# Attention: the softmax scale put on the queries at their bias, and the row maximum taken as its negative

## The edit

The scale of the softmax, so far applied in the exponential and in the negative maximum, is applied to the queries as they leave PSUM: the activation that adds their bias (line 373) gets it as its scale for the four query tiles, and the query columns of the bias are scaled once, ahead of the loop. The scores come out scaled, the exponential has no scale, and the reduction writes the negative of the maximum itself; the separate product, its wait, the tile `row_max` and the semaphore `max_done` are gone.

```diff
-        row_max, neg_max = sb("row_max", [P, 2, 4]), sb("neg_max", [P, 12, 4])
+        neg_max = sb("neg_max", [P, 12, 4])
...
             act.wait_ge(const_loaded, 16 * CONST_LOADS)
+            act.activation(bias_qk[:, 0:KT], bias_qk[:, 0:KT], ACT.Copy, scale=SCALE).then_inc(bias_scaled, 1)
             act.wait_ge(taps_stored, 32)
+            act.wait_ge(bias_scaled, 1)
...
                     ins = act.activation(probs[:, u % 2, cols], s_bank[u % 2][:, cols], ACT.Exp,
-                                         bias=neg_max[:, u, j:j + 1], scale=SCALE,
+                                         bias=neg_max[:, u, j:j + 1],
                                          accum_out=row_sum[:, qt, 4 * g + r:4 * g + r + 1])
...
                             ins = act.activation(q_rot[:, i % 2, m, :], bank[:, m * T:(m + 1) * T], ACT.Identity,
-                                                 bias=bias_qk[:, tile:tile + 1])
+                                                 bias=bias_qk[:, tile:tile + 1], scale=SCALE if tile < KT else 1.0)
...
                 dve.wait_ge(scores_done, b.n * 12 + (u + 1))
-                dve.tensor_reduce(row_max[:, u % 2, 0:nh], s_bank[u % 2][:].rearrange("p (h k) -> p h k", h=nh),
-                                  AX.X, ALU.max).then_inc(max_done, 1)
-                dve.wait_ge(max_done, b.n * 12 + (u + 1))
-                dve.tensor_scalar(neg_max[:, u, 0:nh], row_max[:, u % 2, 0:nh], -SCALE, None, ALU.mult).then_inc(neg_done, 1)
+                dve.tensor_reduce(neg_max[:, u, 0:nh], s_bank[u % 2][:].rearrange("p (h k) -> p h k", h=nh),
+                                  AX.X, ALU.max, negate=True).then_inc(neg_done, 1)
```

More of the change, by code:

```diff
@@ L175, in attention @@
         wo_done, res_biased, x_mid_done = sem("wo_done"), sem("res_biased"), sem("x_mid_done")
-        scores_done, max_done, neg_done, exp_done = sem("scores_done"), sem("max_done"), sem("neg_done"), sem("exp_done")
+        bias_scaled, scores_done, neg_done, exp_done = sem("bias_scaled"), sem("scores_done"), sem("neg_done"), sem("exp_done")
         pt_done, p_hi_done, p_lo_done, pv_done = sem("pt_done"), sem("p_hi_done"), sem("p_lo_done"), sem("pv_done")
```

## The program it belongs to

```python
qkv = x @ Wqkv.T + bqkv
q, k, v = jnp.split(qkv, 3, axis=-1)
q, k, v = (to_heads(q), to_heads(k), to_heads(v))
q = _rope(q)
k = _rope(k)
scale = 1.0 / jnp.sqrt(jnp.float32(HD))
att = jnp.einsum('bhqd,bhkd->bhqk', q, k) * scale
att = jnp.where(causal, att, -jnp.inf)
att = jax.nn.softmax(att, axis=-1)
y = jnp.einsum('bhqk,bhkd->bhqd', att, v)
```

## The kernel as it stood

| what | value |
|---|---|
| time, median of 3 runs | 2823.43 us (2819.05 to 2827.8) |
| the profiled execution | 2820.54 us, span 2818.8 us, granted clock 0.97 |
| busy share of the span | TensorE 94%, VectorE 51%, ScalarE 41%, GpSimd 30% |
| busy from 400 to 600 us (attention) | TensorE 191.39, VectorE 155.46, ScalarE 124.99, GpSimd 70.45 us |
| the last unit's line 447 in attention starts at | 848.3 us |

### Profiler output for the unedited kernel

The page is one execution under the profiler, slowest core; times in us unless marked ns, Lnnn a source line. Parts: engine busy times, 40 slices in busy tenths (PEclk is TensorE's granted clock), DMA queues, the critical chain, the costliest instruction groups (busy, mean ns, idle before and its releaser), DMA issues. The chain is left out here.

```text
span 2818.8 us, 44059 instructions
## 1 busy us (share of the span) xinstructions
PE 2638.2 (94%) x14984; PEld 2300.8 (82%) x14984; DVE 1435.6 (51%) x2819; ACT 1152.1 (41%) x2829; POOL 838.0 (30%) x770
## 2 busy tenths in 40 slices
PE   6999999999996888888699999999999999999998
PEld 5888888888885777777678888888888888888887
DVE  5777878778764999999732211222121221112211
ACT  4665666666654555555342222222222222222222
POOL 2433323333225999999400000000081000000000
PEclk8899999999977999999799999999999999999999
DMA  6464664646532444444343110111122111011100
GB/s 138 72 106 87 95 106 82 98 88 96 99 61 83 131 130 139 129 139 129 130 141 118 60 50 11 60 60 60 67 83 75 60 60 60 7 53 60 60 15 15
DMA packets 129943, 233.68 MB, mean 83 GB/s; under 512 B 12312, under 2 KB 20792, under 8 KB 129824
## 3 DMA queue, kind: packets, MB, share of 16 engines
q1 hardware_dynamic: 125104, 223.12, 32.9%
q0 software_dynamic: 2560, 8.39, 0.9%
q10 hardware_dynamic: 2160, 0.53, 0.1%
HBM read 131.18 MB, written 50.50 MB: 64 GB/s over the span
## 5 line engine op out<-in xcount | busy, mean ns | idle before, releaser
L1406 DVE TENSOR_TENSOR h_lo<-hid,h_hi 128x512 fp32r<-128x512 f32 x256 | 183.0, 715 | 1077.7 <-ACT h_hi L1340 1077.7
L1336 ACT ACTIVATE hid<-moe_bank,b_cols 128x512 f32<-128x512 f32 x256 | 176.6, 690 | 1023.4 <-PE moe_bank L748 1023.3
L746 PE MATMUL moe_bank<-z_hi,w_hi 128*128 128x512 f32 x1024 | 399.4, 390 | 2.8 <-DVE w_lo L1392 2.8
L746 PE MATMUL moe_bank<-w_hi,h_hi 128*128 128x512 f32 x1024 | 398.5, 389 | 1.3 <-DVE h_lo L1406 1.3
L747 PE MATMUL moe_bank<-z_lo,w_hi 128*128 128x512 f32 x1024 | 399.2, 390 | 0.0
L748 PE MATMUL moe_bank<-z_hi,w_lo 128*128 128x512 f32 x1024 | 399.1, 390 | 0.0
L748 PE MATMUL moe_bank<-w_hi,h_lo 128*128 128x512 f32 x1024 | 398.4, 389 | 0.0
L747 PE MATMUL moe_bank<-w_lo,h_hi 128*128 128x512 f32 x1024 | 398.3, 389 | 0.0
L746 PE MATMUL conv_bank<-kv_hi,taps_hi 128*128 128x320 f32 (+1 forms) x640 | 203.7, 318 | 45.1 <-DVE terms L1016 20.6
L334 ACT ACTIVATE probs<-attn_bank,neg_max 128x128 f32<-128x128 f32 (+1 forms) x512 | 209.6, 420 | 61.2 <-DVE neg_max L447 60.5
L746 PEld LDWEIGHTS moe_bank<-z_hi,w_hi 128*128 128x128 f32 x1024 | 192.8, 188 | 43.0 <-issue 2.9
(11 more groups left out here) (188 smaller groups left out, 5720.9 us busy)
## 6 DMA issues: line engine op xcount, KB each, us to landing
q_stack<-r_hi SPq DMA_DIRECT2D x64, 256.0 KB, 5.6
k_stack<-r_hi SPq DMA_DIRECT2D x64, 256.0 KB, 5.9
z_hi<-zT_d SPq DMA_DIRECT2D x16, 1024.0 KB, 7.4
z_lo<-zT_d SPq DMA_DIRECT2D x16, 1024.0 KB, 9.4
x_rows<-x_d SPq DMA_DIRECT2D x16, 1024.0 KB, 8.2
x_in<-in_x SPq DMA_DIRECT2D x16, 512.0 KB, 4.3
q_stack<-r_lo SPq DMA_DIRECT2D x32, 256.0 KB, 7.0
k_stack<-r_lo SPq DMA_DIRECT2D x32, 256.0 KB, 7.2
```

Source lines behind the costliest of these rows:

```text
L746: pe.matmul(out, lhs[0], rhs[0], start=first, stop=False)
L1336: act.activation(hid[:, j % 2, :], h_bank[j % 4][:], ACT.Gelu_apprx_tanh, bias=b1_cols[:, e, j:j + 1]).then_inc(h_bank_free, 1)
L1406: dve.tensor_tensor(h_lo[:, j % 2, :], hid[:, j % 2, :], h_hi[:, j % 2, :].bitcast(F32), ALU.subtract).then_inc(h_low, 1)
```

## On the chip

Run time stayed within half a per cent, down by 0.4%.

The changed kernel took 2810.47 us (median, 2806.06 to 2818.42) against 2823.43 us before: a ratio of 0.996, 95% interval 0.9947 to 0.9972. On another occasion, side by side on one chip, the same two kernels took 2813.12 and 2821.31 us: 0.9968, interval 0.9957 to 0.998. So the change is worth 8 to 13 us, 0.3 to 0.5%. The profiled execution of after took 2806.61 us, the second shortest of its seven, so its trace shows the change at its best.

What follows compares the result with a forecast made beforehand. TensorE was taken to bound attention, idle 32.8 us in 46 waits for ScalarE's exponentials. Saving 46 x 0.52 gives 24 us at most; two thirds to three quarters, 17 us, gives 2806 us, range 2796 to 2818.

Steps and rivals of the forecast that it cites:

- TensorE bounds attention, and the product stands in the chain that it waits for: In attention, TensorE idles 32.8 us in 46 waits for exponentials; the change takes one VectorE instruction per unit from that chain.
- The products are stretched while GpSimd multiplies in SBUF, and the reduction from PSUM is not: In attention, products of 0.17 us average 307 ns, held by GpSimd; the maximum read from PSUM keeps 690 ns.
- Seven tenths of TensorE's waits stand behind a stretched product: Of 46 waits in attention, seven tenths save 0.65 us, the rest 0.21 us: 24 us at most, 17 us expected.
- In some waits the eviction of the transposed probabilities then ends last: In attention, this and waits shorter than the saving leave two thirds to three quarters of 24 us, 17 us.
- The scale costs nothing: The scale rides in the query bias activation that is there anyway; one bias product at the start costs nothing visible.
- The strongest way to a slower kernel: In attention, the negating reduction takes a second pass of 0.69 us; 59 waits grow by 0.48 us, 28 us: 2851 us.

## Afterwards

### Why the time was right and its reasons only in part

The prediction was 2806 us, 17 us faster, in a range of 2796 to 2818 us. The measured time was 2810.47 us, 13 us faster, and in a second comparison 8 us faster, half of the forecast.

The main cause: the gain is that of taking the separate VectorE product out from between the maximum and the exponential; moving the scale gives none of it. With the scale on the queries and the product kept the kernel took 2821.3 us, as before (ratio 1.0); without the product 2813.1 us. Of these 8.2 us, 3.8 came when the product was only kept from being stretched behind GpSimd (an operand read from PSUM, 160 ns instead of 295, 2817.5 us). The other 4.4 came with the instruction itself. The 95% intervals are some 3 us to either side, so the split is rough.

- *TensorE bounds attention, and the product stands in the chain that it waits for.* Right. One product fewer took 8 us off; one more, hardly stretched itself (191 ns), added 18 us (2839.5 us) and raised TensorE's wait for the exponentials from 32.8 to 42.6 us. In a pair of traces with nearly the same granted clock (0.970 before, 0.969 after) TensorE was busy for 2638.2 and 2639.0 us, and the 6.5 us by which the changed kernel was shorter were all idle time of TensorE.
- *The products are stretched while GpSimd multiplies in SBUF, and the reduction from PSUM is not.* Right. All 51 products over 0.3 us in the trace of before end within 0.03 us of the end of a GpSimd operation, the negating reduction keeps 690 ns, and a product that reads PSUM is never stretched (164 ns at most). The Trainium skill ("SBUF — State Buffer", section "Who interferes with whom") says that a reduction never contends with GpSimd on trn2, while the product with a scalar can; the trace agrees, 690 ns for the reduction against a mean of 307 ns for a product of 0.17. As the reduction also reads PSUM, no run tells its kind from its operand.
- *Seven tenths of TensorE's waits stand behind a stretched product.* This step failed. No row was given for it; it is the mix of ScalarE's waits, of which 45 of 59 stand behind a stretched product. Of TensorE's 46 waits only 1 does. By unit (512 columns of scores, twelve to a sequence), TensorE waits for the exponentials ahead of units 0, 4 and 6, whose products take 0.17 us; the stretched ones are those of units 5, 7, 9 and 10. The term was to be 24 us at most, 17 us as likeliest. TensorE's wait for the exponentials fell by 3.6 us (32.8 to 29.2), in another trace of the changed kernel by 4.5 us (to 28.3); with the scale moved and the product kept it was 30.5 us in a kernel as slow as before, so even this fall is partly scatter.
- *In some waits the eviction of the transposed probabilities then ends last.* The wrong successor for the stretched units. ScalarE's wait for the maximum fell from 60.5 to 31.9 us, while its wait for GpSimd's rotation rose from 31.3 to 57.8 us: ScalarE works in order, the high part of the rotated tile stands ahead of the next exponentials, and GpSimd had not become faster.
- *The scale costs nothing.* Right: ratio 1.0 (0.9992 to 1.0009) with the scale alone.
- *The strongest way to a slower kernel, a second pass of the negating reduction, 28 us.* It did not come: the reduction takes 690 ns either way. (The 28 us counted ScalarE's 59 waits, where the main sum counted TensorE's 46.)
- *Left out of the sum: the granted clock, the share of its full 2.4 GHz that TensorE is given.* It is not constant in attention. In the trace of before, 8 of 12 sequences in the steady stretch have a piece at the lower level, 1.2 GHz, and take 50.8 us, the other four 48.9. With the scale moved and the product kept 7 of 12 have one, in two traces of the changed kernel 7 and 6; with a second product in the chain all 12. The mean clock of the executions rose from 0.9700 to 0.9714, some 8 us less at the lower level. Each of these us costs 0.46 to 0.49 us, going by a run with VectorE's work in another order whose clock was 0.958, and 0.2 us, going by a line through the 25 executions of before. So the clock may have brought 2 to 4 us of the 8.2, an estimate. The further 5 us of the first comparison lie within the spread of executions (the same changed kernel took 2806.1 us at 0.974 and 2818.4 us at 0.970).

So the time came out near the forecast in part by luck: a term about four times too large stood in for others that were missing, and the second comparison gave half of it. A longer chain and another order of the work did go with a lower clock (0.9673 and 0.959 in the mean); that the shorter chain raises it is not shown, as no run held the clock fixed and the trace with the product kept has 0.971. Nor is it settled how the stretched units act on TensorE. With the product put back into these four alone the kernel took 2817.7 us, with the product back in units 0, 4 and 6 alone 2815.8 us, where the loss is not clear of noise; so by the times the stretched units carry more than half of the gain, although TensorE has hardly a wait of its own ahead of them.

The largest wait, 1.4 us of about 2.1 in a sequence, isn't the softmax's at all: the maximum of unit 4 stands on VectorE behind the next sequence's statistics, which wait for their input. With the statistics one step later this wait was gone, but TensorE waited 31.5 us for the sum of the values (3.4 in the changed kernel), the clock fell to 0.958, and the kernel took 2854.4 us.

### What to carry to other kernels

Sort the waits of the engine that sets the time by the place in the schedule before you multiply: a wait of the engine in between, or a stretched instruction, need not be a wait of the last engine (here 45 of 59 stood behind a stretched product on ScalarE, 1 of 46 on TensorE), and an in-order engine soon finds something else to wait for. A tiny VectorE operation from SBUF to SBUF can cost several times its own length while GpSimd works in SBUF; fold it into its neighbour or let it read PSUM. A chain that is only just hidden behind TensorE can cost more when it grows than it gives back when it shrinks: here one product more cost 18 us, one fewer gave 8.

### What the runs showed of the hardware that was not expected

- With VectorE's statistics one step later TensorE's waits for ScalarE and VectorE were at most 2.1 us each in attention, and its idle time over the whole execution was 184.7 us against 177.3 and 173.3 us in the changed kernel. Yet the granted clock was 0.958 against 0.974 and 0.969, and the same matmuls kept it busy for 32 to 44 us longer.
- A product of 2 or 4 elements on a partition is held until GpSimd's operation ends: put back in the units beside GpSimd's rotation it took 0.60 us in the mean, elsewhere 0.17 us.
- The reduction to the negative of the maximum costs what the plain one does, 690 ns.
